# Cross-attention and ternary feed-forward: masked keys as the mean of the kept ones instead of a mask matmul

## The chip, the cores and the metric

The kernel runs on one core of a Trainium2 chip. The metric is the device time of one execution in microseconds: before, the median of three runs is 750.64 us (750.0 to 752.14). Smaller is better.

## The reference, cut to what matters

Inputs: x (8 batches, 512 rows, width 512), a context (8, 120 keys, 512), and an integer mask (8, 120); a key whose mask is 0 is dropped. All float32.

```
x = x + attention(layernorm(x), ctx)       # 16 heads of width 32
    q = (ln @ Wq + bq) / sqrt(32); k = ctx @ Wk + bk; v = ctx @ Wv + bv
    scores = where(mask == 0, -1e20, q . k)           # per head, 512 x 120
    out = softmax(scores) @ v, heads side by side, @ Wo + bo
x = x + ffn(layernorm(x))                  # inner width 2048
    three products with ternary weights (round(w / mean|w|)) and activations
    rounded to 127 steps of each row's maximum: down(silu(gate(x)) * up(x))
```

If every key of a batch is masked, all scores are equal and the softmax is uniform over the 120 keys.

## The kernel before, in words

The attention phase runs over 32 slots s = 0..31. A slot is one group of four heads (m = s % 4) of one batch (b = s // 4): 128 columns of q, k and v. The feed-forward phase follows, over 32 tiles of 128 rows. The order on each engine is written out by hand, one function `slot(s)` per engine; engines meet by semaphores, and each takes its instructions strictly in that order. The bracketed names below are the functions of the code.

TensorE in slot s: scores of slot s (`head_scores`, L701: for each of the four heads k_hi x q_hi, k_hi x q_lo, k_lo x q_hi, in four row groups of the array that run side by side, into four PSUM banks SC; then four mask matmuls, L713, each of one row that adds -2^66 at masked columns and twice that at the eight pad columns; each bank waits for the exponentials of the slot before); transpose of an x tile five ahead (`turn_x`, L664); a part of the output projection of tile s - 5 (`project_o`, L761, ten of its twelve matmuls); `turn_max` (L723), a transpose of the partial maxima; the last two of project_o; `value_product` of slot s - 1 (L741 the values, L745 the denominators, with a block of ones as stationary operand); `take_max` (L730), which subtracts the maxima from the scores in PSUM; `project_q` of slot s + 1 (L695); `project_kv` of slot s + 2 (L674 k, L677 v), straight from the loaded context `ctx_sb`. In slots 0 to 4 project_q stands ahead of turn_max and project_o is absent.

VectorE in slot s: the four `maxima` over keys (L1139) and a copy (L1143); the low part of x (L1111); `split_max` (L1147, L1150, L1155, which writes mm); the first sum; `attention_out` of slot s - 1 (L1162 to L1172); layer norm statistics of a tile seven ahead (`norm1`, L1097); then q_lo (L1116) of slot s + 1, and k_lo (L1122) and v_sb with its bias (`value_bias`, L1131) of slot s + 2, which end the slot.

ScalarE: rounds the high parts (q_hi L926, k_hi L919, xn_hi L912, att_hi L940), does the exponentials (L947), in slots 0 to 5 also the sums of |w| (L904).

GpSimd in slot s: `spread_max` (L566, writes spread, which take_max waits for); in slots 1 to 4 `low_wo` (L548); from slot 4 `residual` (L544, x_res); `low_att` (L556) of slot s - 1, which waits for att_hi; `rstd1_of` (L529, L531) and `norm1_apply` (L536, x_in) of a tile seven ahead.

SyncE issues nearly all DMAs. At the start: four x tiles, wq(0), ctx(0), wk(0), wv(0), bv, wk(1), wv(1), wq(1), then the mask row broadcast to 128 partitions, then further x tiles and weights. ctx(b) for b >= 2 is loaded in slot 4(b - 1). Before slot 0 VectorE makes mask_rows from the mask (L1238).

Of the kernel before, what the change touches and what calls it, by code (L numbers as in the profile page):

```python
# [123 lines left out]

def build(nc, x, ctx_t, mask_row, wq, wk, wv, wo, bq, bk, bv, bo, w_all, out):
    with ExitStack() as stack:
# [47 lines left out]
        v_sb = sb("v_sb", [P, 4, P])  # L174
        ctx_sb = sb("ctx_sb", [P, 2, KC, SK])
        region_p = cursor[0]
# [9 lines left out]
        att_lo = sb("att_lo", [P, 2, G, S], F32R)  # L186
        neg_in, _ = place("neg_in", [P, B, SK], I32, region_a)
        wq_sb, _ = place("wq_sb", [P, G, KC * P], F32, region_a + half_a)
# [14 lines left out]
        pick = sb("pick", [P, P], F32R)  # L203
        ones_row = sb("ones_row", [P, S], F32R)
        mask_rows = sb("mask_rows", [P, B, P], F32R)

# [53 lines left out]
        def sem(name):  # L260
# [48 lines left out]

        IDENT_DONE, POOL_SETUP = 10, 16  # L310

# [4 lines left out]
        def _(sp):  # L316
# [206 lines left out]
        def _(pool):  # L523
# [75 lines left out]
            nc.gpsimd.memset(w_sums[:], 0.0).then_inc(setup_pool, 1)  # L599
            nc.gpsimd.memset(k_hi[:, :, SK:P].bitcast(F32), 0.0).then_inc(setup_pool, 1)  # L600
            nc.gpsimd.memset(k_lo[:, :, SK:P].bitcast(F32), 0.0).then_inc(setup_pool, 1)
            nc.gpsimd.memset(ones_row[:].bitcast(F32), 1.0).then_inc(setup_pool, 1)
            nc.gpsimd.memset(mask_rows[:, :, SK:P].bitcast(F32), 2 * NEG).then_inc(setup_pool, 1)
            assert IDENT_DONE + 6 == POOL_SETUP
            rstd1_of(0)
# [3 lines left out]
            rstd1_of(2)  # L609
            rstd1_of(3)  # L610
            for n in (4, 5, 6):
                rstd1_of(n)
                norm1_apply(n)

            def slot(s):
                spread_max(s)
                if 1 <= s < 5:
                    low_wo(s - 1)
                if 4 <= s < 31:
                    residual(s - 4)  # L620
                if s == 30:
                    residual(27)
                if s == 31:
                    residual(28)
                if s >= 28:
                    norm2_root(Lin(s - 28), s - 28)
                    if s >= 29:
                        steps_of(Lin(s - 29), s - 29)
                    norm2_apply(s - 28, s % 2)
                if s > 0:  # L630
                    low_att(s - 1)
                if s + 7 < NS:
                    rstd1_of(s + 7)
                    norm1_apply(s + 7)
# [22 lines left out]
        def _(pe):  # L657
# [9 lines left out]
            def project_kv(s, where):  # L667
                b, m = s // G, s % G
                pe.wait_ge(ctx_loaded[b % 2], 16 * (b // 2 + 1))
                if s < G:  # L670
                    pe.wait_ge(wk_in[m], 16)
                    pe.wait_ge(wv_in[m], 16)
                for c in range(KC):
                    nc.tensor.matmul(where[:, 0:SK], wk_sb[:, m, c, :], ctx_sb[:, b % 2, c, :],  # L674
                                     start=(c == 0), stop=(c == KC - 1))
                for c in range(KC):
                    mm_ = nc.tensor.matmul(where[0:SK, 256:256 + P], ctx_sb[:, b % 2, c, :],  # L677
                                           wv_sb[:, m, c, :], start=(c == 0), stop=(c == KC - 1))
                mm_.then_inc(kv_proj, 1)
# [19 lines left out]
            def head_scores(s):  # L699

                b, four = s // G, s % 4  # L701
                pe.wait_ge(q_lo_out, s + 1)
                pe.wait_ge(k_lo_out, s + 1)
                for k, (k_part, q_part) in enumerate(((k_hi, q_hi), (k_hi, q_lo), (k_lo, q_hi))):
                    for hl in range(HG):
                        rows = slice(hl * DH, (hl + 1) * DH)
                        if k == 0 and s > 0:
                            pe.wait_ge(probs_out, (s - 1) * HG + hl + 1)
                        nc.tensor.matmul(SC[hl][:], k_part[rows, four, :], q_part[rows, :], start=(k == 0), stop=False,  # L709
                                         tile_position=(hl * DH, 0))  # L710
                for hl in range(HG):
                    row = slice(hl * DH, hl * DH + 1)
                    mm_ = nc.tensor.matmul(SC[hl][:], mask_rows[row, b, :], ones_row[row, :], start=False, stop=True,  # L713
                                           tile_position=(hl * DH, 0))
                mm_.then_inc(scores, 1)
# [18 lines left out]
            def value_product(s):  # L734
# [166 lines left out]
        def _(act):  # L901
# [13 lines left out]
            def projected_k(s, where):  # L915
                act.wait_ge(kv_proj, s + 1)
                if s >= 4:
                    act.wait_ge(scores, s - 3)
                nc.scalar.activation(k_hi[:, s % 4, 0:SK], where[:, 0:SK], ACT.Identity, bias=bk_sb[:, s % G:s % G + 1])\  # L919
                    .then_inc(k_hi_out, 1)  # L920
# [169 lines left out]
        def _(dve):  # L1090
# [29 lines left out]
            def split_k(s, where):  # L1120
                dve.wait_ge(k_hi_out, s + 1)
                nc.vector.scalar_tensor_tensor(out=k_lo[:, s % 4, 0:SK], in0=where[:, 0:SK],  # L1122
                                               scalar=bk_sb[:, s % G:s % G + 1],
                                               in1=k_hi[:, s % 4, 0:SK].bitcast(F32), op0=ALU.add, op1=ALU.subtract)\
# [117 lines left out]
            dve.wait_ge(bv_in, 16)  # L1242
            split_k(0, OX)
# [7 lines left out]
            def slot(s):  # L1251
# [159 lines left out]
```

## Time and profile before

| | us |
|---|---|
| median of three runs | 750.64 (750.0 to 752.14) |
| the profiled execution | 750.01 |
| its span, first to last instruction | 748.2 |
| TensorE busy | 719.2 (96%) |
| VectorE busy | 570.4 (76%) |
| ScalarE busy | 490.1 (66%) |
| GpSimd busy | 300.2 (40%) |

The attention phase takes a little over half of the span, the feed-forward phase the rest. In the names below PE is TensorE's matmuls, PEld its weight loads, DVE VectorE, ACT ScalarE, POOL GpSimd. A line such as L1139 is a line of the kernel before. Several instructions of one kind in a row are merged in a timeline ("x4"); the bracket at the end of a row is the idle time ahead of it and what ended it.

### The profile page before, as it was taken

Reading aid. Unit: us, or ns where it says so; the run is one execution under the profiler, and the core shown is the slowest. Engines: PE = TensorE matmul, PEld = TensorE weight load, DVE = VectorE, ACT = ScalarE, POOL = GpSimd, SP = SyncE. Lnnn points to the kernel's source line nnn. Section 1 sums busy time; section 2 is a strip of 40 time slices with the busy share of each in tenths; the row PEclk is TensorE's granted clock in tenths of the full one; section 3 lists DMA queues with packets and bytes.
Section 4 is the critical chain, followed back from the end, with each engine's and each line's share of the span. In section 5 each row is a group of like instructions: output and inputs, shape, how many; then the busy total and the mean of one; then the engine's idle time right before and its main releaser. Section 6 shows DMA issues by size and latency. Waiting matters only on the chain.

```text
span 748.2 us, 13425 instructions
## 1 busy us (share of the span) xinstructions
PE 719.2 (96%) x4146; PEld 409.6 (55%) x4146; DVE 570.4 (76%) x1235; ACT 490.1 (66%) x680; POOL 300.2 (40%) x340
## 2 busy tenths in 40 slices
PE   5789989999999999999998999999999999999997
PEld 4655557667676676766654444444444444444443
DVE  6788767777777777766776688888888888888874
ACT  2688535555555555554554678888888777887873
POOL 4545745465554655532555122333223332233300
PEclk9999999999999999999999999999999999999999
DMA  9868333535444353446377355655555555555542
GB/s 317 325 239 291 103 122 118 164 109 164 127 140 145 124 169 112 127 129 252 99 234 240 92 139 148 147 142 122 139 147 147 139 124 137 148 146 140 127 103 81
DMA packets 126790, 116.32 MB, mean 155 GB/s; under 512 B 87967, under 2 KB 88991, under 8 KB 126743
## 3 DMA queue, kind: packets, MB, share of 16 engines
q1 hardware_dynamic: 126455, 115.72, 52.5%
q8 instruction: 26, 0.43, 0.2%
q14 instruction: 21, 0.17, 0.1%
q10 hardware_dynamic: 288, 0.00, 0.0%
HBM read 72.18 MB, written 23.07 MB: 127 GB/s over the span
## 4 chain that ended last, share of the span: by engine, by line
PE 80%; DVE 6%; POOL 6%; ACT 4%; issue 4%; DMA 0%; POOLq 0%; DVEq 0%; ACTq 0%
PE bank L846 12%; PE bank L830 12%; PE bank L832 12%; PE bank L695 12%; PE bank L761 10%; PE bank L741 3%; PE bank L674 3%; PE bank L709 3%; PE bank L677 3%; PE bank L745 3%; DVE part L1139 2%; PE bank L664 2%; PE bank L730 2%; POOL x_in L536 1%; ACT hid L1035 1%
## 5 line engine op out<-in xcount | busy, mean ns | idle before, releaser
L830 PE MATMUL bank<-w_tern,xq_b 128*128 128x512 bf16 x512 | 194.0, 379 | 2.9 <-DVE hid L1301 2.2
L832 PE MATMUL bank<-w_tern,xq_b 128*128 128x512 bf16 x512 | 194.0, 379 | 0.0
L846 PE MATMUL bank<-w_tern,hid_t 128*128 128x512 bf16 x512 | 129.8, 379 | 0.0
L1028 ACT ACTIVATE gate<-bank,s_gu 128x512 f32<-128x512 f32 x128 | 86.4, 677 | 54.1 <-PE bank L832 53.5
L947 ACT ACTIVATE probs<-bank 128x512 f32<-128x512 f32 x128 | 66.1, 604 | 85.2 <-PE bank L730 85.2
L1301 DVE TENSOR_TENSOR hid<-bank,gate 128x512 f32<-128x512 f32 x128 | 88.1, 688 | 37.7 <-ACT gate L1028 35.2
L572 POOL TENSOR_TENSOR ve<-mv,consts 128x1 f32<-128x1 f32 x32 | 6.1, 189 | 216.8 <-DVE mv L1188 216.8
L1304 DVE TENSOR_REDUCE hmax<-hid 128x1 f32<-128x512 f32 x128 | 87.8, 686 | 4.4
L830 PEld LDWEIGHTS bank<-w_tern,xq_b 128*128 128x128 bf16 x512 | 50.0, 98 | 69.2 <-issue 11.6
L1035 ACT ACTIVATE hid<-hid,consts,hq 128x1024 f32<-128x1024 f32 x62 | 76.5, 1235 | 13.7 <-DVE hq L1318 13.7
L1139 DVE TRANSPOSE_TENSOR_REDUCE part<-bank 128x16 f32<-128x512 f32 x128 | 80.3, 685 | 6.4 <-PE bank L713 6.4
L846 PEld LDWEIGHTS bank<-w_tern,hid_t 128*128 128x128 bf16 x512 | 50.0, 98 | 60.2
L832 PEld LDWEIGHTS bank<-w_tern,xq_b 128*128 128x128 bf16 x512 | 50.0, 98 | 57.1
L556 POOL TENSOR_TENSOR att_lo<-rden,att_hi 128x512 fp32r<-128x512 f32 x32 | 41.2, 1288 | 88.0 <-ACT att_hi L940 88.0
L1043 ACT ACTIVATE hid_q<-hid,consts 128x1024 bf16<-128x1024 f32 x62 | 71.2, 1148 | 2.5
L580 POOL TENSOR_SCALAR z<-xl,mv,rstd 128x512 f32<-128x512 f32 x32 | 66.5, 2078 | 0.1
L536 POOL TENSOR_SCALAR x_in<-x_in,mv,rstd 128x512 f32<-128x512 f32 x28 | 58.2, 2080 | 2.9
L566 POOL TENSOR_TENSOR spread<-mm,near 128x512 fp32r<-128x512 f32 x32 | 33.5, 1047 | 60.7 <-DVE mm L1155 60.7
L912 ACT ACTIVATE xn_hi<-bank 128x512 fp32r<-128x512 f32 x32 | 19.2, 598 | 40.2 <-PE bank L664 40.1
L1162 DVE TRANSPOSE_TENSOR_REDUCE rden<-bank 128x16 f32<-128x512 f32 x32 | 22.9, 717 | 26.4 <-PE bank L745 26.4
L761 PE MATMUL bank<-wo_hi,att_lo 128*128 128x512 f32 x128 | 41.6, 414 | 0.3 <-POOL att_lo L556 0.3
L1116 DVE SCALAR_TENSOR_TENSOR q_lo<-bank,bq_sb,q_hi 128x512 fp32r<-128x512 f32 x32 | 24.0, 749 | 23.0 <-ACT q_hi L926 23.0
(110 smaller groups left out, 1293.9 us busy)
## 6 DMA issues: line engine op xcount, KB each, us to landing
w_abs<-in_w_all SPq DMA_DIRECT2D x24, 512.0 KB, 5.1
w_raw<-in_w_all SPq DMA_DIRECT2D x24, 512.0 KB, 5.3
x_in<-in_x SPq DMA_DIRECT2D x32, 256.0 KB, 3.0
x_res<-in_x SPq DMA_DIRECT2D x32, 256.0 KB, 3.3
x_d<-x SPq DMA_DIRECT2D x32, 256.0 KB, 2.1
xl<-x_d SPq DMA_DIRECT2D x32, 256.0 KB, 2.7
x_b<-x_d SPq DMA_DIRECT2D x32, 256.0 KB, 3.2
out_y<-y_out SPq DMA_DIRECT2D x32, 256.0 KB, 2.0
```

What stands on the lines that cost most here:

```text
L580: nc.gpsimd.tensor_scalar(z[:, two, :], xl[:, four, :], mv2[:, four, 0:1], rstd2[:, four:four + 1], ALU.subtract, ALU.mult).then_inc(z_out, 1)
L695: mm_ = nc.tensor.matmul(where[:], w_part[:, m, c, :], x_part[b % 2][:, c, :], start=(k == 0 and c == 0), stop=(k == 2 and c == KC - 1))
L761: mm_ = nc.tensor.matmul(where[:], a_part[:, b % 2, m, j * P:(j + 1) * P], w_part[:, m, :], start=(k == 0), stop=(k == len(O_PARTS) - 1))
L830: nc.tensor.matmul(gates[:], xq_b[:, four, c, :], w_tern[:, unit_place(u), c, :], start=(c == 0), stop=(c == KC - 1))
L832: mm_ = nc.tensor.matmul(ups[:], xq_b[:, four, c, :], w_tern[:, unit_place(FU + u), c, :], start=(c == 0), stop=(c == KC - 1))
L846: mm_ = nc.tensor.matmul(YB[two][:], hid_t[:, four, quarter * KC + c, :], w_tern[:, unit_place(2 * FU + quarter), c, :], start=(quarter == ...
L1028: nc.scalar.activation(gate[:, u % 2, :], (where or GB[u % 2])[:], ACT.Silu, scale=s_gu[:, four, 0:1])\
L1035: nc.scalar.activation(hid[:, two, cols], hid[:, two, cols], ACT.Identity, scale=hq[:, two:two + 1], bias=consts[:, 5:6]).then_inc(hid_rou ...
L1043: nc.scalar.activation(hid_q[:, two, cols], hid[:, two, cols], ACT.Identity, bias=consts[:, 2:3]).then_inc(hid_cast, 1)
L1139: nc.vector.tensor_reduce(part[:, hl, 0, :], SC[hl][:].rearrange("p (j r) -> p j r", r=32), AX_X, ALU.max, apply_transpose=True).then_inc( ...
L1301: nc.vector.tensor_tensor(hid[:, two, cols], (where or UB[u % 2])[:], gate[:, u % 2, :], ALU.mult)\
L1304: nc.vector.tensor_reduce(hmax4[:, two, u:u + 1], hid[:, two, cols], AX_X, ALU.max, apply_absolute_value=True).then_inc(hid_max, 1)
```

## The change

The mask no longer enters the scores by a matmul. The context, padded from 120 to 128 rows, is multiplied by 0 at masked rows (`mask_ctx`, GpSimd) into a second tile `ctx_k`; then the mean of the kept rows is put in their place (`mean_ctx`, VectorE). So masked and pad keys have the score of the mean context, which is not above the greatest kept score. Their rows in V are zero (`value_bias` multiplies by keep_key; `mask_bias` on GpSimd makes a bias that is zero there), and so are their rows in the stationary operand of the denominators' matmul, `keep_head`. A batch without a kept key has all 120 rows kept in V and denominators, with a context of zero in K.

`mask_ctx(b)` stands in GpSimd's slot 4(b - 1) + 1 behind the residual and ahead of low_att, `mask_bias(b)` at the same place one slot later, `mean_ctx(b)` at the end of VectorE's slot 4(b - 1) + 1; those of batch 0 stand before slot 0. The mask is loaded twice, as rows and as columns, right behind wk(0). The columns of k_hi, k_lo and of k's matmuls are 128 instead of 120. Four memsets on GpSimd go.

```diff
 # SyncE, start
             load_wk(0)
+            sp.dma_start(mask_in_rows[:].rearrange("p b n -> p (b n)"), mask_row.broadcast_to([P, B * P]))\
+                .then_inc(mask_in, 16)
+            sp.dma_start(mask_in_cols[:], mask_col).then_inc(mask_in, 16)
             load_wv(0)
...
-            sp.dma_start(neg_in[:].rearrange("p b n -> p (b n)"), mask_row.broadcast_to([P, B * SK])).then_inc(mask_in, 16)
 # GpSimd
+            def mask_ctx(b):
+                if b > 0:
+                    pool.wait_ge(masked_out, b * 2)
+                pool.wait_ge(drop_out, 1)
+                nc.gpsimd.tensor_scalar(keep[:], drop[:, b, :], -1.0, 1.0, ALU.mult, ALU.add).then_inc(masked_out, 1)
+                pool.wait_ge(masked_out, b * 2 + 1)
+                pool.wait_ge(ctx_loaded[b % 2], 16 * (b // 2 + 1))
+                if b >= 2:
+                    pool.wait_ge(kv_proj, (b - 1) * G)
+                nc.gpsimd.tensor_tensor(ctx_k[:, b % 2], ctx_sb[:, b % 2], keep[:].unsqueeze(1).broadcast_to([P, KC, P]),
+                                        ALU.mult).then_inc(masked_out, 1)
+            def mask_bias(b):
+                if b == 0:
+                    pool.wait_ge(bv_in, 16)
+                    pool.wait_ge(keep_step, 5)
+                else:
+                    pool.wait_ge(v_out, b * G)
+                nc.gpsimd.tensor_scalar(bv_kept[0:SK, :], bv_sb[0:SK, :], keep_key[0:SK, b:b + 1], 0.0,
+                                        ALU.mult, ALU.add).then_inc(bv_out, 1)
...
             rstd1_of(3)
+            mask_ctx(0)
+            mask_bias(0)
             for n in (4, 5, 6):
...
                     residual(s - 4)
+                b = s // G + 1
+                if s % G == 1 and b < B:
+                    mask_ctx(b)
+                if s % G == 2 and b < B:
+                    mask_bias(b)
 # TensorE
-                pe.wait_ge(ctx_loaded[b % 2], 16 * (b // 2 + 1))
+                pe.wait_ge(ctx_out, (b + 1) * KC)
...
-                    nc.tensor.matmul(where[:, 0:SK], wk_sb[:, m, c, :], ctx_sb[:, b % 2, c, :],
+                    nc.tensor.matmul(where[:, 0:P], wk_sb[:, m, c, :], ctx_k[:, b % 2, c, :],
...
-                for hl in range(HG):
-                    row = slice(hl * DH, hl * DH + 1)
-                    mm_ = nc.tensor.matmul(SC[hl][:], mask_rows[row, b, :], ones_row[row, :], start=False, stop=True,
-                                           tile_position=(hl * DH, 0))
...
-                    mm_ = nc.tensor.matmul(DEN[hl * DH:(hl + 1) * DH, :], ones[0:SK, 0:DH],
+                    mm_ = nc.tensor.matmul(DEN[hl * DH:(hl + 1) * DH, :], keep_head[0:SK, s // G, :],
 # VectorE
-                nc.vector.tensor_tensor(v_sb[0:SK, s % 4, :], where[0:SK, 256:256 + P],
-                                        bv_sb[0:SK, m * P:(m + 1) * P], ALU.add).then_inc(v_out, 1)
+                b = s // G
+                dve.wait_ge(bv_out, b + 1)
+                nc.vector.scalar_tensor_tensor(out=v_sb[0:SK, s % 4, :], in0=where[0:SK, 256:256 + P],
+                                               scalar=keep_key[0:SK, b:b + 1], in1=bv_kept[0:SK, m * P:(m + 1) * P],
+                                               op0=ALU.mult, op1=ALU.add).then_inc(v_out, 1)
+            def mean_ctx(b):
+                dve.wait_ge(masked_out, b * 2 + 2)
+                nc.vector.tensor_reduce(ctx_sum[:], ctx_k[:, b % 2, :, 0:SK], AX_X, ALU.add).then_inc(mean_step, 1)
+                dve.wait_ge(mean_step, b * 2 + 1)
+                nc.vector.tensor_scalar(ctx_mean[:], ctx_sum[:], per_kept[:, b:b + 1], 0.0, ALU.mult, ALU.add)\
+                    .then_inc(mean_step, 1)
+                dve.wait_ge(mean_step, b * 2 + 2)
+                for c in range(KC):
+                    nc.vector.scalar_tensor_tensor(out=ctx_k[:, b % 2, c, :], in0=drop[:, b, :], scalar=ctx_mean[:, c:c + 1],
+                                                   in1=ctx_k[:, b % 2, c, :], op0=ALU.mult, op1=ALU.add)\
+                        .then_inc(ctx_out, 1)
...
                 split_x(n, SC[n])
+            dve.wait_ge(mask_in, 32)
+            nc.vector.tensor_scalar(drop[:], mask_in_rows[:], 0.0, 1.0, ALU.is_equal, ALU.mult).then_inc(drop_out, 1)
+            dve.wait_ge(drop_out, 1)
+            nc.vector.tensor_reduce(kept[:], drop[:, :, 0:SK], AX_X, ALU.add).then_inc(keep_step, 1)
...
+            nc.vector.reciprocal(per_kept[:], kept[:]).then_inc(kept_out, 1)
+            dve.wait_ge(kept_out, 2)
+            mean_ctx(0)
+            dve.wait_ge(keep_step, 5)
+            nc.vector.tensor_copy(keep_head[:], keep_key[:].unsqueeze(2).broadcast_to([P, B, DH])).then_inc(keep_step, 1)
             norm1(4)
             low_wq(1)
-            dve.wait_ge(mask_in, 16)
-            nc.vector.tensor_scalar(mask_rows[:, :, 0:SK], neg_in[:], 0.0, NEG, ALU.is_equal, ALU.mult)\
-                .then_inc(mask_out, 1)
...
                     value_bias(s + 2, where)
+                if s % G == 1 and s // G + 1 < B:
+                    mean_ctx(s // G + 1)
```

The dots in VectorE's start stand for five steps on tiles of 128 x 8: keep_key and kept, each set to "all kept" in a batch without a kept key.

## Rows read from the trace of the kernel before

**Rows 1.** Windows: stretch, length, busy PE, PEld, DVE, ACT, POOL, granted clock, DMA share, GB/s.
```profile
29.60:33.50 3.90, 3.84 (x22) 3.36 (x22) 1.94 (x4) 2.06 (x4) 1.67 (x4) 0.61 0.91 363
...
100.00:104.50 4.50, 1.89 (x23) 1.35 (x16) 3.68 (x10) 0.13 (x2) 3.34 (x4) 1.00 0.00 0
...
133.18:144.95 11.77, 11.77 (x82) 7.93 (x82) 8.99 (x20) 6.51 (x10) 6.36 (x7) 1.00 0.45 136
```

**Rows 2.** The chain of waits in a settled slot: start, length (us), what.
```profile
162.30 0.23 PE bank L713 x4
...
165.45 0.27 PE bank L723
...
171.40 0.88 PE bank L674 x8
172.28 0.88 PE bank L677 x8
```

**Rows 3.** The timeline of the same slot, VectorE and GpSimd: start, length (us), instructions, idle.
```profile
162.09 0.28 DVE L1131 TENSOR_TENSOR v_sb<-bank,bv_sb 120x128 f32<-120x128 f32 x1
...
162.59 2.51 DVE L1139 TRANSPOSE_TENSOR_REDUCE part<-bank 128x16 f32<-128x512 f32 x4 [0.22 <-PE bank L713]
...
163.13 2.08 POOL L536 TENSOR_SCALAR x_in<-x_in,mv,rstd 128x512 f32<-128x512 f32 x1
...
165.13 0.20 DVE L1143 COPY part<-part 128x64 f32<-128x64 f32 x1
...
167.72 1.28 POOL L544 TENSOR_TENSOR x_res<-x_res,bo_sb 128x512 f32<-128x512 f32 x1
...
172.72 1.29 POOL L556 TENSOR_TENSOR att_lo<-rden,att_hi 128x512 fp32r<-128x512 f32 x1 [3.73 <-ACT att_hi L940]
```

**Rows 4.** The chain of waits in slots 1 to 3.
```profile
44.03 1.29 POOL wo_lo L548
...
49.54 1.03 POOL spread L566
...
59.83 1.03 POOL spread L566
```

**Rows 5.** The timeline of slots 1 and 2.
```profile
44.70 2.50 DVE L1139 TRANSPOSE_TENSOR_REDUCE part<-bank 128x16 f32<-128x512 f32 x4
...
48.07 0.27 PE L723 MATMUL bank<-ident,part 128*128 128x128 f32 x1
...
48.92 0.25 DVE L1155 SCALAR_TENSOR_TENSOR mm<-m_all,is_low,m_hi 128x32 fp32r<-128x32 f32 x1
...
54.78 0.28 DVE L1131 TENSOR_TENSOR v_sb<-bank,bv_sb 120x128 f32<-120x128 f32 x1
```

**Rows 6.** Groups of VectorE instructions by line and shape: total us, mean ns.
```profile
L1304 DVE TENSOR_REDUCE hmax<-hid 128x1 f32<-128x512 f32 x128 | 87.8, 686 | 4.4
L1139 DVE TRANSPOSE_TENSOR_REDUCE part<-bank 128x16 f32<-128x512 f32 x128 | 80.3, 685 | 6.4 <-PE bank L713 6.4
...
L1122 DVE SCALAR_TENSOR_TENSOR k_lo<-bank,bk_sb,k_hi 128x120 fp32r<-128x120 f32 x32 | 11.0, 343 | 24.1 <-ACT k_hi L919 24.1
```

**Rows 7.** The timeline before slot 0.
```profile
10.11 2.61 DVE L1111 TENSOR_TENSOR xn_lo<-bank,xn_hi 128x512 fp32r<-128x512 f32 x4
...
15.97 0.65 DVE L1238 TENSOR_SCALAR mask_rows<-neg_in 128x960 fp32r<-128x960 int32 x1
...
17.13 1.05 PE L674 MATMUL bank<-ctx_sb,wk_sb 128*128 128x120 f32 x8
```

**Rows 8.** The timeline at the end of slot 4, VectorE beside GpSimd.
```profile
77.38 1.28 POOL L556 TENSOR_TENSOR att_lo<-rden,att_hi 128x512 fp32r<-128x512 f32 x1
...
78.08 0.63 DVE L1143 COPY part<-part 128x64 f32<-128x64 f32 x1
...
79.55 2.08 POOL L536 TENSOR_SCALAR x_in<-x_in,mv,rstd 128x512 f32<-128x512 f32 x1
...
80.38 0.25 DVE L1155 SCALAR_TENSOR_TENSOR mm<-m_all,is_low,m_hi 128x32 fp32r<-128x32 f32 x1
```

More of the change, by code:

```diff
@@ L122, in unit_place, with build @@
     return (8, 10, 4, 6, 9, 11, 5, 7, 0, 1, 2, 3)[u]
-def build(nc, x, ctx_t, mask_row, wq, wk, wv, wo, bq, bk, bv, bo, w_all, out):
+def build(nc, x, ctx_t, mask_row, mask_col, wq, wk, wv, wo, bq, bk, bv, bo, w_all, out):
     with ExitStack() as stack:
@@ L174, in build @@
         v_sb = sb("v_sb", [P, 4, P])
-        ctx_sb = sb("ctx_sb", [P, 2, KC, SK])
+        ctx_sb = sb("ctx_sb", [P, 2, KC, P])
+        ctx_k = sb("ctx_k", [P, 2, KC, P])
         region_p = cursor[0]
@@ L186, in build @@
         att_lo = sb("att_lo", [P, 2, G, S], F32R)
-        neg_in, _ = place("neg_in", [P, B, SK], I32, region_a)
+        mask_in_rows, at = place("mask_in_rows", [P, B, P], I32, region_a)
+        mask_in_cols, at = place("mask_in_cols", [P, B], I32, at)
+        assert at <= region_a + half_a
         wq_sb, _ = place("wq_sb", [P, G, KC * P], F32, region_a + half_a)
@@ L203, in build @@
         pick = sb("pick", [P, P], F32R)
-        ones_row = sb("ones_row", [P, S], F32R)
-        mask_rows = sb("mask_rows", [P, B, P], F32R)
+        drop = sb("drop", [P, B, P])
+        keep = sb("keep", [P, P])
+        keep_key = sb("keep_key", [P, B])
+        keep_head = sb("keep_head", [P, B, DH])
+        kept = sb("kept", [P, B])
+        none_kept = sb("none_kept", [P, B])
+        per_kept = sb("per_kept", [P, B])
+        ctx_sum = sb("ctx_sum", [P, KC])
+        ctx_mean = sb("ctx_mean", [P, KC])
+        bv_kept = sb("bv_kept", [P, D])
         region_h = cursor[0]
@@ L308, in build @@
             sem("spread_out"), sem("res_out"), sem("rstd2_step"), sem("s_gu_out"))
-        IDENT_DONE, POOL_SETUP = 10, 16
+        IDENT_DONE, POOL_SETUP = 10, 12
         block = stack.enter_context(nc.Block())
@@ L599, in _ @@
             nc.gpsimd.memset(w_sums[:], 0.0).then_inc(setup_pool, 1)
[L600 to L604, printed above, removed]
+            assert IDENT_DONE + 2 == POOL_SETUP
             rstd1_of(0)
@@ L673, in project_kv @@
                 for c in range(KC):
-                    nc.tensor.matmul(where[:, 0:SK], wk_sb[:, m, c, :], ctx_sb[:, b % 2, c, :],
+                    nc.tensor.matmul(where[:, 0:P], wk_sb[:, m, c, :], ctx_k[:, b % 2, c, :],
                                      start=(c == 0), stop=(c == KC - 1))
                 for c in range(KC):
-                    mm_ = nc.tensor.matmul(where[0:SK, 256:256 + P], ctx_sb[:, b % 2, c, :],
+                    mm_ = nc.tensor.matmul(where[0:SK, 256:256 + P], ctx_sb[:, b % 2, c, 0:SK],
                                            wv_sb[:, m, c, :], start=(c == 0), stop=(c == KC - 1))
@@ L708, in head_scores @@
                             pe.wait_ge(probs_out, (s - 1) * HG + hl + 1)
-                        nc.tensor.matmul(SC[hl][:], k_part[rows, four, :], q_part[rows, :], start=(k == 0), stop=False,
-                                         tile_position=(hl * DH, 0))
-                for hl in range(HG):
-                    row = slice(hl * DH, hl * DH + 1)
-                    mm_ = nc.tensor.matmul(SC[hl][:], mask_rows[row, b, :], ones_row[row, :], start=False, stop=True,
-                                           tile_position=(hl * DH, 0))
+                        mm_ = nc.tensor.matmul(SC[hl][:], k_part[rows, four, :], q_part[rows, :], start=(k == 0),
+                                               stop=(k == 2), tile_position=(hl * DH, 0))
                 mm_.then_inc(scores, 1)
@@ L773, in _ @@
             pe.wait_ge(setup_pool, POOL_SETUP)
-            pe.wait_ge(mask_out, 1)
+            pe.wait_ge(keep_step, 6)
             pe.wait_ge(pick_out, 1)
@@ L918, in projected_k @@
                     act.wait_ge(scores, s - 3)
-                nc.scalar.activation(k_hi[:, s % 4, 0:SK], where[:, 0:SK], ACT.Identity, bias=bk_sb[:, s % G:s % G + 1])\
+                nc.scalar.activation(k_hi[:, s % 4, :], where[:, 0:P], ACT.Identity, bias=bk_sb[:, s % G:s % G + 1])\
                     .then_inc(k_hi_out, 1)
@@ L1121, in split_k @@
                 dve.wait_ge(k_hi_out, s + 1)
-                nc.vector.scalar_tensor_tensor(out=k_lo[:, s % 4, 0:SK], in0=where[:, 0:SK],
+                nc.vector.scalar_tensor_tensor(out=k_lo[:, s % 4, :], in0=where[:, 0:P],
                                                scalar=bk_sb[:, s % G:s % G + 1],
-                                               in1=k_hi[:, s % 4, 0:SK].bitcast(F32), op0=ALU.add, op1=ALU.subtract)\
+                                               in1=k_hi[:, s % 4, :].bitcast(F32), op0=ALU.add, op1=ALU.subtract)\
                     .then_inc(k_lo_out, 1)
@@ L1234, in _ @@
                 split_x(n, SC[n])
+            dve.wait_ge(mask_in, 32)
+            nc.vector.tensor_scalar(drop[:], mask_in_rows[:], 0.0, 1.0, ALU.is_equal, ALU.mult).then_inc(drop_out, 1)
+            dve.wait_ge(drop_out, 1)
+            nc.vector.tensor_reduce(kept[:], drop[:, :, 0:SK], AX_X, ALU.add).then_inc(keep_step, 1)
+            nc.vector.tensor_scalar(keep_key[:], mask_in_cols[:], 0.0, 1.0, ALU.not_equal, ALU.mult).then_inc(keep_step, 1)
+            dve.wait_ge(keep_step, 1)
+            nc.vector.tensor_scalar(none_kept[:], kept[:], float(SK), 1.0, ALU.is_equal, ALU.mult).then_inc(keep_step, 1)
+            nc.vector.tensor_scalar(kept[:], kept[:], -1.0, float(SK), ALU.mult, ALU.add).then_inc(keep_step, 1)
+            dve.wait_ge(keep_step, 4)
+            nc.vector.tensor_tensor(keep_key[:], keep_key[:], none_kept[:], ALU.max).then_inc(keep_step, 1)
+            nc.vector.tensor_tensor(kept[:], kept[:], none_kept[:], ALU.max).then_inc(kept_out, 1)
+            dve.wait_ge(kept_out, 1)
+            nc.vector.reciprocal(per_kept[:], kept[:]).then_inc(kept_out, 1)
[3 more added lines that the diff above has]
+            nc.vector.tensor_copy(keep_head[:], keep_key[:].unsqueeze(2).broadcast_to([P, B, DH])).then_inc(keep_step, 1)
             norm1(4)
             low_wq(1)
-            dve.wait_ge(mask_in, 16)
-            nc.vector.tensor_scalar(mask_rows[:, :, 0:SK], neg_in[:], 0.0, NEG, ALU.is_equal, ALU.mult)\
-                .then_inc(mask_out, 1)
             dve.wait_ge(setup_pool, POOL_SETUP)
             split_q(0, DEN)
-            dve.wait_ge(bv_in, 16)
             split_k(0, OX)
@@ L1375, in _ @@
             finish(Lin(NS - 1), (NS - 1) % 4, (NS - 1) % 2)
-_ARRAYS = ("x", "ctx_t", "mask_row", "wq", "wk", "wv", "wo", "bq", "bk", "bv", "bo", "w_all")
+_ARRAYS = ("x", "ctx_t", "mask_row", "mask_col", "wq", "wk", "wv", "wo", "bq", "bk", "bv", "bo", "w_all")
 def kernel(**inputs):
@@ L1391 @@
     w_all = np.stack(packed).reshape(UNITS, P, 2, CW).transpose(0, 2, 1, 3).reshape(CHUNKS, P, CW)
+    ctx, mask = (np.concatenate([t, t[:, :P - SK]], axis=1) for t in (a["ctx_1024"], a["mask_BxS2_ik0"]))
     arrays = {
         "x": a["x"],
-        "ctx_t": a["ctx_1024"].transpose(0, 2, 1).reshape(B, KC, P, SK).transpose(0, 2, 1, 3),
-        "mask_row": a["mask_BxS2_ik0"].reshape(1, B * SK),
+        "ctx_t": ctx.transpose(0, 2, 1).reshape(B, KC, P, P).transpose(0, 2, 1, 3),
+        "mask_row": mask.reshape(1, B * P), "mask_col": mask.T,
         "wo": a["L0_xattn_Wo"],
```

5 lines of the change are left out of this document (3 added, 2 removed).

## The prediction

> **What bounds the kernel now.** I read the table of windows first, then the chain of waits in one slot of the attention phase, then the timeline of the same slot, and last chain and timeline of the first slots. In a settled slot TensorE is busy for 11.77 us of 11.77, VectorE for 8.99, GpSimd for 6.36 [rows 1]: by shares TensorE is the bound and the others have 2.8 and 5.4 us to spare. The chain [rows 2] is all TensorE, and the four mask matmuls (L713) hold 0.23 us of it. But the timeline shows a second path exactly as long. VectorE starts the four maxima when the scores end (162.59), needs 2.51 us, then copies, and TensorE's transpose L723 stands at 165.45 in the chain: 162.59 + 2.51 + about 0.25 for the copy and two hand-overs is 165.35, a tenth before TensorE gets there. Ahead of the maxima VectorE was idle for only 0.22 us, having just finished v_sb [rows 3]. So between the end of the scores and L723 both engines are full. Whatever is put on VectorE right before the maxima comes out as time.
>
> In slots 1 to 4 another loop holds. Chain: wo_lo on GpSimd from 44.03, then att_lo, rstd and x_in, then spread at 49.54 and the next spread at 59.83 [rows 4], 10.29 us a slot, GpSimd with hardly a gap from wo_lo to spread. There the scores are not on the path, but everything new on GpSimd is. VectorE's mm is ready at 49.17, 0.37 us before spread(2) [rows 5]: that is all the slack VectorE has there.
>
> Sums are made against the profiled execution: 748.2 us span, 750.0 us its time, 0.6 us below the median of 750.64.
>
> **The change part by part.**
>
> *Mask matmuls.* One group of four costs 0.23 us per slot [rows 2]. For the VectorE path to gain as much, v_sb must be done earlier, and it gets longer: it turns from two-operand (0.28 us at 128 columns, [rows 3]) into a scalar_tensor_tensor, which is k_lo's form (0.343 us at 120 columns, [rows 6]), and k_hi and k_lo grow from 120 to 128 columns, about 0.01 us each. That is +0.08 us on a path with 0.22 us of idle, so about 0.2 us are left: I take 0.21. Maxima that follow plain slots number 20 from slot 6 to 31 (26 less the six below): 4.2 us; with slots 0, 1 and 5, where the chain also runs through TensorE, 4.6 us gained. Bounds: 0.14 (idle less growth) to 0.23 us a slot, 3.2 to 5.3 us over these 23.
>
> *mean_ctx(b) on VectorE*, at the end of slots 1, 5, ... 25, behind v_sb and ahead of the next maxima. Its parts: a reduction of 480 elements, 480/512 of L1304's 686 ns, 0.65 us [rows 6]; a tiny tensor_scalar, at most the 0.25 us of mm [rows 5], 0.2 taken; four scalar_tensor_tensor of 128 columns, SBUF only, between mm's 0.25 (32 columns) and k_lo's 0.34 (120 columns, from PSUM): 0.33 each. Back to back they start 0.08 us before the one ahead ends (the four maxima, 685 ns each, take 2.51 [rows 3, 6]), so 0.25 each, 1.0 for four. With two hand-overs 1.9 us; bounds 1.5 (0.2 each, small ops short) and 2.4 (no overlap). In the six settled slots the masked context has long been made (GpSimd, next part), so there is no wait in it; but of the 1.9 only the 0.22 idle are covered, and v_sb's growth comes on top: 1.9 + 0.08 - 0.22 = 1.75 us. TensorE's turn_x and ten of project_o go ahead, then L723 waits and nothing behind it (value products, take_max, project_q) can pass, in order as it is. It is not made up later, TensorE having no idle time. 6 x 1.75 = 10.5 us (bounds 8.2 to 13.6).
>
> *mask_ctx and mask_bias on GpSimd.* keep: a quarter of x_res's 1.28 or of x_in's 2.08 us [rows 3], 0.32 to 0.52, 0.5 taken; the product over 512 columns between spread's 1.03 [rows 4] and 1.28, 1.2 taken; 1.75 us with the hand-over. mask_bias has x_in's form and width: 2.05 us (1.28 if it runs as x_res does). In settled slots both stand behind x_res, where GpSimd then waits 3.73 us for att_hi [rows 3]: hidden, and without that cover 1.8 or 2.0 us would fall on att_lo, which nobody wants before the batch is complete. The context load is issued a slot earlier than its reader and is not late.
>
> In slots 1 and 2 there is no such cover. Slot 1: wo_lo(0) ends at 45.32 [rows 4], mask_ctx(1) at 47.07; only then mean_ctx(1) can start on VectorE, where maxima(2) were due at 44.70 [rows 5]. Reduction to 47.75; the small op is held by att_lo on GpSimd until 48.35 (a copy was held so, 0.63 us, while att_lo ran, [rows 8]); multiply-adds to 49.6. Maxima(2) are 4.9 us late; L723 stood at 48.07 [rows 5], 0.6 after its input, so it and mm are 4.3 late, and spread(2) 4.0 us (3.4 without the hold). Slot 2: one period after 44.03, wo_lo(1) ends at 55.60; mask_bias(1) to 57.65; v_sb(4) waits for it, where it ran at 54.78 [rows 5]: 2.9 late. TensorE's turn_x and project_q stand behind v_sb(4), so L723 and mm are as late: spread(3) is 2.6 us later still. Bounds of both together: 4.0 (short GpSimd forms) to 8.0.
>
> *Clock.* TensorE idles some 4 us in each of these two slots. Behind a lull of like kind at 27 to 29.6 the granted clock was 0.61 from 29.6 to 33.5 [rows 1], a mix of the 1.2 and 2.4 GHz levels, which cost 3.9 x 0.39 = 1.5 us; after the 2.6 us stall of slot 7, in the midst of full work, it stayed at 1.00 [rows 1]. I count one such fall in slots 1 to 3, 1.5 us (0 to 3.0), and none in the settled slots, whose 1.75 us stalls lie as slot 7's did.
>
> *Start.* VectorE is done with split_x at 12.72. Then drop (0.69, as the old mask_rows 0.65 for 960 columns, [rows 7]), the count of kept keys (960 elements, 1.25 by L1304), four small dependent steps (0.7): 15.4; mask_ctx(0) runs beside from 13.4 to 15.2; mean_ctx(0) to 17.3. project_kv(0) began at 17.13, so it waits 0.3; keep_head and norm1(4), now behind mean_ctx(0), push GpSimd's x_in(4) and with it x_in(5), which turn_x(5) waits for: 0.8 us taken, 0.3 to 2.5. The two mask loads pass wv and the later weights on SP's queue by two issues; their readers are later.
>
> *Wider k.* k's matmuls go from 120 to 128 columns, the shape the v half already streams; both take 0.88 us per eight [rows 2]: nothing to 0.06 us a slot, 0.3 us in all taken (0 to 1.8). Denominators keep their shape. The feed-forward phase is untouched.
>
> Sum: -4.6 + 10.5 + 4.0 + 2.6 + 1.5 + 0.8 + 0.3 = +15.1; 750.0 + 15.1 = 765.
>
> **The rivals.**
> 1. *The additions run in idle time* (faster). VectorE's 2.8 and GpSimd's 5.4 us per slot are more than any addition, and then only the matmuls count: -0.22 x 29 = -6.4, 744 us. It is decided by where the idle time lies: it needs 1.9 us ahead of the maxima, and there are 0.22 [rows 3]. 6%.
> 2. *Short additions.* Multiply-adds at 0.2, short GpSimd forms, no clock loss: -5.3 + 8.2 + 4.0 + 0.4 = +7.3, 757 us. For it: each of these prices comes from a neighbouring form. 14%; another 3% for within 0.3%, where slots 1 and 2 are made up as well.
> 3. *The multiply-adds are held by GpSimd.* A VectorE copy that met GpSimd's att_lo took 0.63 us for a usual 0.20 [rows 8, 3]. In settled slots mean_ctx's multiply-adds would start at 163.3 beside x_in, which runs from 163.13 to 165.21 [rows 3]; held to its end they lose 1.9 us more, six times: 11 us, 776 us. Against it: mm, of the same kind, took its 0.25 us in the middle of an x_in [rows 8]. 9%. The Trainium skill's GPSIMD Engine Reference, section Key points, speaks for it: the two engines share SBUF interfaces, with contention from VectorE instructions of two SBUF inputs, as these are. By that rule the sum would be 776; the trace agrees for two-operand work on GpSimd and not for x_in.
> 4. *The clock falls after every stall*: six times 1.5 more, 774 us. Against it the stall of slot 7. 7%.
>
> **How the numbers follow.** Forecast 61%, around 765 (759 to 771, as the bounds of its terms won't all fall on one side). The range takes in rival 2 and reaches to rival 4: 756 to 774, with faster, the held case and the tails outside. A run of this kernel tells 0.3%, 2.3 us, from no change. Faster by more: rival 1, 6%. Within: 3%. Slower: 91%.
>
> **What would show it.** Right: settled slots of 11.55 us with every fourth near 13.5, L723 waiting there on part with mean_ctx ahead of it on VectorE; spread(2) and spread(3) 4.0 and 6.6 us later against spread(1); v_sb(4) waiting for bv_kept; no change from the first gate matmul on. Wrong: no idle time of TensorE at those places, multiply-adds above 0.5 us, or a granted clock under 1.00 in settled slots.

## The result and the profile after

The changed kernel takes 778.24 us (median of four runs, 775.33 to 779.6), the kernel before 751.39 us beside it (750.0 to 753.01): a ratio of 1.0345, 95% interval 1.0317 to 1.0373. It is slower, as forecast, but by 26.9 us at the medians where 15.1 were forecast, and outside the range. The traces compared here are of executions of 779.6 and 750.0 us, the longest of the four after and the shortest of the four before, 29.6 apart.

First the table of windows of the changed kernel (columns as in [rows 1]: stretch, length, busy times, granted clock third from the end).

```profile
53.00:57.00 4.00, 3.69 (x17) 0.78 (x17) 2.17 (x7) 0.00 (x0) 1.05 (x1) 0.50 0.42 160
...
102.91:106.91 4.00, 4.00 (x22) 0.79 (x20) 1.42 (x6) 0.00 (x0) 2.94 (x3) 0.58 0.41 136
116.27:120.27 4.00, 4.00 (x14) 3.12 (x13) 0.69 (x1) 0.60 (x1) 0.00 (x0) 0.57 0.00 0
209.00:212.84 3.84, 3.84 (x22) 0.80 (x21) 1.29 (x4) 0.00 (x0) 2.94 (x3) 0.60 0.53 149
212.84:224.53 11.69, 11.60 (x79) 7.74 (x78) 9.05 (x20) 6.51 (x10) 5.70 (x6) 1.00 0.27 94
```

Every stretch of 4 us in it but the last begins behind a wait of TensorE, and in each of the four the granted clock is 0.50 to 0.60 with TensorE busy for nearly all of it: it works at the lower of its levels (1.2 GHz) for most of that time. The second and the fourth lie behind a settled mean, the third behind slot 7's own wait; [rows 1] had 1.00 over a whole settled slot.

Now the timeline of the changed kernel, one fence for its four places in order of time: before slot 0, slots 1 and 2, the end of the settled slot 13 with its mean and the transpose of slot 14, and the plain slot 16. Each row is start, length, engine, line; the bracket is the idle time ahead of it and what ended it.

```profile
12.46 0.68 DVE L1288 TENSOR_SCALAR drop<-mask_in_rows 128x1024 f32<-128x1024 int32 x1
13.18 1.15 DVE L1290 TENSOR_REDUCE kept<-drop 128x8 f32<-128x960 f32 x1
...
17.77 1.16 PE L714 MATMUL bank<-ctx_k,wk_sb 128*128 128x128 f32 x8 [0.35 <-DVE ctx_k L1182]
...
46.84 1.30 POOL L584 TENSOR_TENSOR ctx_k<-ctx_sb,keep 128x512 f32<-128x512 f32 x1
...
48.10 1.30 POOL L572 TENSOR_TENSOR att_lo<-rden,att_hi 128x512 fp32r<-128x512 f32 x1
48.17 0.65 DVE L1176 TENSOR_REDUCE ctx_sum<-ctx_k 128x4 f32<-128x480 f32 x1 [2.14 <-POOL ctx_k L584]
...
48.86 0.56 DVE L1178 TENSOR_SCALAR ctx_mean<-ctx_sum,per_kept 128x4 f32<-128x4 f32 x1
...
53.31 0.48 PE L759 MATMUL bank<-ident,part 128*128 128x128 f32 x1 [3.79 <-DVE part L1195]
...
62.54 0.69 POOL L593 TENSOR_SCALAR bv_kept<-bv_sb,keep_key 120x512 f32<-120x512 f32 x1
...
63.34 0.35 DVE L1169 SCALAR_TENSOR_TENSOR v_sb<-bank,keep_key,bv_kept 120x128 f32<-120x128 f32 x1 [1.49 <-POOL bv_kept L593]
...
202.95 0.64 DVE L1176 TENSOR_REDUCE ctx_sum<-ctx_k 128x4 f32<-128x480 f32 x1
...
203.62 0.23 DVE L1178 TENSOR_SCALAR ctx_mean<-ctx_sum,per_kept 128x4 f32<-128x4 f32 x1
203.71 2.10 POOL L552 TENSOR_SCALAR x_in<-x_in,mv,rstd 128x512 f32<-128x512 f32 x1
203.89 1.53 DVE L1182 SCALAR_TENSOR_TENSOR ctx_k<-drop,ctx_mean,ctx_k 128x128 f32<-128x128 f32 x4
...
205.34 2.50 DVE L1191 TRANSPOSE_TENSOR_REDUCE part<-bank 128x16 f32<-128x512 f32 x4
...
208.12 0.33 PE L759 MATMUL bank<-ident,part 128*128 128x128 f32 x1 [2.32 <-DVE part L1195]
...
230.98 2.08 POOL L552 TENSOR_SCALAR x_in<-x_in,mv,rstd 128x512 f32<-128x512 f32 x1
232.75 0.35 DVE L1195 COPY part<-part 128x64 f32<-128x64 f32 x1
```

In the settled slot the forecast's mechanism is plain: mean_ctx fills VectorE from 202.95 to 205.34, 2.39 us; only then the maxima start, and TensorE's transpose (L759, [rows 2] had it as L723) has waited 2.32 us for them. What was not forecast stands directly behind: the stretch from 209.00 at clock 0.60.

The start of GpSimd's spread marks the slots (as in [rows 4]). Slot by slot, after less before, the 29.5 us of span are: before spread(1) 1.2; from spread(1) to spread(3) 7.2 (4.0 and 3.2); the six intervals in which a settled mean_ctx stands ahead of the maxima 13.0 (13.6 to 14.1 each instead of 11.6 to 11.8); the intervals behind five of these, 9.1 (four of 13.2 to 13.5 instead of 11.77, and one of 17.59 instead of 14.58, in which slot 7's wait lies); all plain slots together -1.9; behind spread(31) 1.0. The last is a fall of the clock as well: at the start of the feed-forward phase TensorE begins its first gate matmul behind 2.08 us of idle time (0.73 in the kernel before), and from 423.84 to 427.84 the granted clock is 0.59. Of all eight traces here only this one and e1's have such a fall (e1 0.59 from 424 to 428); they take 357.9 and 358.5 us from spread(31) to the end, the other six 356.7 to 357.1.

### The profile page after: what moved, and what is told of

Read it like the earlier page. It is cut to its first block, busy times and chain, and to the rows that moved or that the text cites. A ratio compares the mean times of both kernels' runs of the same rounds, so it can differ in the third digit from the quotient of the medians.

```text
span 777.7 us, 13290 instructions
## 1 busy us (share of the span) xinstructions
PE 728.3 (94%) x4018; PEld 406.7 (52%) x4018; DVE 591.8 (76%) x1291; ACT 488.7 (63%) x680; POOL 317.3 (41%) x360
## 4 chain that ended last, share of the span: by engine, by line
PE 73%; DVE 15%; issue 4%; POOL 4%; ACT 3%; DMA 2%; SPq 0%; DVEq 0%; POOLq 0%; ACTq 0%
PE bank L882 14%; PE bank L866 14%; PE bank L868 14%; PE bank L735 11%; DVE part L1191 8%; PE bank L777 4%; PE bank L797 3%; PE bank L781 3%; PE bank L714 3%; PE bank L717 3%; PE bank L766 2%; ACT k_hi L955 1%; DMA x_d<-x 1%; DVE v_sb L1169 1%; PE bank L759 1%
```

## The experiments

**e1, TensorE kept at work while it waits.** Nine matmuls without use, into a bank that is overwritten next, ahead of the transpose in the slots with a settled mean. All else is the changed kernel.

```diff
                     project_o(s - 5 if s < 31 else 27, OX, 0, 10)
+                if s % G == 2 and 6 <= s < 28:
+                    pe.wait_ge(den_step, (s - 1) * 4)
+                    for _ in range(9):
+                        nc.tensor.matmul(PV[:], wq_hi[:, 0, 0, :], wq_hi[:, 0].rearrange("p c n -> p (c n)"),
+                                         start=True, stop=True)
```

> The changed kernel with nine idle-time matmuls (128x128 by 512 columns, into the PV bank, overwritten by the next value product) between the ten matmuls of project_o and turn_max in slots 6, 10, 14, 18, 22 and 26, where TensorE now stands still for 2.3 us because mean_ctx is ahead of the maxima on VectorE. Nine at 0.23 us fill 2.1 us of it; mean_ctx itself is untouched. Theory A (the standstill makes the granted clock fall to about 0.6 for the 3.8 us after it, and the value products, denominators and take_max then run at the 1.2 GHz level): the clock stays at 1.00 there, the value products take 1.0 us again instead of 1.87, and about 1.5 us a slot comes back in five or six slots: 7 to 9 us, 770 us against 778. Theory B (the 1.5 us are lost to something else in those slots, such as GpSimd's spread or the DMA): no change or slower, 778 to 780.

Measured: 771.75 us (768.97 to 772.98), ratio 1.025, interval 1.0216 to 1.0284. Timeline of its slot 10, and the window behind:

```profile
153.42 2.23 PE L836 MATMUL bank<-wq_hi 128*128 128x512 f32 x9
155.90 0.33 PE L759 MATMUL bank<-ident,part 128*128 128x128 f32 x1 [0.25 <-DVE part L1200]
```

```profile
155.00:159.00 4.00, 3.75 (x27) 1.24 (x25) 3.02 (x9) 0.00 (x0) 1.77 (x2) 1.00 0.10 38
```

The transpose still stands behind the maxima and the mean slots still take 13.7 to 14.1 us; but the clock stays at 1.00, and the intervals behind them fall from 13.2 to 13.5 back to 11.5 to 11.9. The ratio falls by 0.0095, some 7 us. So that part of the loss is the clock behind the wait, not anything that the mean itself delays. Behind slot 7's own wait, which was not filled, the clock fell here too (15.93 there instead of 14.58).

**e2, the copy of the maxima as a two-operand maximum.**

```diff
-                nc.vector.tensor_copy(part[:, :, 1, :], part[:, :, 0, :]).then_inc(part_out, 1)
+                nc.vector.tensor_tensor(part[:, :, 1, :], part[:, :, 0, :], part[:, :, 0, :], ALU.max).then_inc(part_out, 1)
```

> The changed kernel with VectorE's copy of the partial maxima written as a two-operand maximum of the same tile with itself; same shape, same place. Theory A (in plain settled slots the copy, 0.35 us instead of 0.20, is held by GpSimd's x_in until that ends, and this takes back most of what the removed mask matmuls gave; a two-operand instruction is not held by x_in, as mm was not): the instruction takes about 0.25 us, plain slots fall from 11.72 to about 11.55 us, which is 2 to 3 us over some 15 slots: 775.5 against 778. Theory B (TensorE's own path, not the copy, sets the plain slots): the copy gets shorter and nothing else moves, 778.

Measured: 774.2 us (774.06 to 774.45), ratio 1.0291, interval 1.0267 to 1.0315. Timeline of a plain slot:

```profile
229.46 2.08 POOL L552 TENSOR_SCALAR x_in<-x_in,mv,rstd 128x512 f32<-128x512 f32 x1
231.22 0.23 DVE L1195 TENSOR_TENSOR part<-part 128x64 f32<-128x64 f32 x1
```

Beside the same x_in the step takes 0.23 us where the changed kernel's copy took 0.35, and plain slots go from 11.72 to 11.57. So the copy, not TensorE or the scores, kept the gain from the plain slots. Not all of the 0.5% is that: of the 5.1 us between the two traces the plain slots are some 1.2, and the rest is mostly falls of the clock that were absent here: behind one of the five means (1.7), before spread(1) and behind spread(31) (1.0 each).

**e3, no mean in batches 1 to 7.** The masked columns of k keep zeros there; everything on GpSimd stays.

```diff
-                if s % G == 1 and s // G + 1 < B:
-                    mean_ctx(s // G + 1)
```

> The changed kernel without mean_ctx in batches 1 to 7: masked keys there keep a zero context in K instead of the mean; all else, the work on GpSimd included, stays. Theory A (mean_ctx ahead of the maxima costs 13 us of waiting and 9 of lower clock in the six settled slots and some 3 in slot 2): 778 less about 25, 752 to 754; the granted clock stays at 1.00 in settled slots. Theory B (a large part of the loss is GpSimd's mask work, or the wider k and v_sb): 758 or more.

Measured: 753.54 us (750.68 to 754.25), ratio 1.0008, interval 0.9992 to 1.0025. A window of one slot's length in the settled slots:

```profile
200.00:211.72 11.72, 11.62 (x79) 7.73 (x78) 9.02 (x20) 6.53 (x10) 6.34 (x7) 1.00 0.41 128
```

The six intervals that had been 13.6 to 14.1 are 11.45 to 11.72 here. Without seven mean_ctx the change costs nothing that can be measured: they, with what follows from them, are the whole net loss. What the mask matmuls gave back is spent on the start (1.2 us), on slots 1 and 2 and on the copy. Slots 1 and 2 are still 3.1 us longer than in the kernel before: mask_ctx(1) makes spread(2) late on GpSimd, TensorE waits 1.79 us for it and goes on at clock 0.64, and in slot 2 V waits 1.50 us for bv_kept.

**e4, batch 1's steps a slot earlier.** mask_ctx(1), mean_ctx(1) and mask_bias(1) all in slot 0, bv_kept in two buffers.

```diff
                 spread_max(s)
+                if s == 0:
+                    mask_ctx(1)
...
-                if s % G == 1 and b < B:
+                if s % G == 1 and 2 <= b < B:
                     mask_ctx(b)
...
+                    if s == 0:
+                        mean_ctx(1)
                     split_k(s + 2, where)
```

> The changed kernel with the three steps of batch 1 moved ahead: mask_ctx(1) behind spread in GpSimd's slot 0, mask_bias(1) at the end of that slot (two buffers for the masked bias), mean_ctx(1) in VectorE's slot 0 ahead of k_lo, where VectorE waited 2.6 us. Theory A (slots 2 and 3 are 7.2 us longer because these steps stand on the path of GpSimd and VectorE in slots 1 and 2): spread(2) and spread(3) come at 10.3 us intervals again, and 6 to 7 us come back: 771 to 772. Theory B (the early loop has other work as late, such as the sums of the weights on ScalarE or the lower clock by itself): 3 us or less.

Measured: 771.72 us (771.49 to 771.89), ratio 1.0259, interval 1.0235 to 1.0284. Slots 2 and 3 are back at 10.28 us, which gives the 7.2 us of these two slots back; but the mean now makes slot 0 late. Its timeline:

```profile
35.49 2.23 POOL L552 TENSOR_SCALAR x_in<-x_in,mv,rstd 128x512 f32<-128x512 f32 x1
35.58 1.49 DVE L1187 SCALAR_TENSOR_TENSOR ctx_k<-drop,ctx_mean,ctx_k 128x128 f32<-128x128 f32 x4
...
37.64 0.66 PE L709 MATMUL bank<-ident,x_in 128*128 128x128 f32 x4 [1.76 <-DVE v_sb L1174]
```

TensorE waits 1.76 us for V behind the mean, and slot 0 takes 12.50 us instead of 10.70. The expected total came out, but partly by other terms: the clock stayed up in four places where it had fallen (behind slot 7's wait, behind two of the settled means, and at the start of the feed-forward phase), and fell in two where it had not (before slot 0, and in slot 26).

**e6, half of the multiply-adds.** Two of mean_ctx's four are left out in batches 1 to 7 (half of the columns of the masked keys keep zeros), so that the step has the size that was forecast for all of it.

```diff
-                for c in range(KC):
+                for c in range(KC if b == 0 else 2):
                     nc.vector.scalar_tensor_tensor(out=ctx_k[:, b % 2, c, :], in0=drop[:, b, :], ...
```

> In batches 1 to 7 two of the four multiply-adds of mean_ctx are left out (half of the columns of ctx_k keep zeros for the masked keys); the place is the changed kernel's. The step then takes about 1.7 us, the size that was predicted for all of it (1.75), and TensorE's standstill ahead of the maxima is about 1.65 us instead of 2.3. Theory A (the failed step is the size: at the predicted size the clock would have held, as it did in every slot of the kernel before): mean slots 13.35, the slots behind them 11.7, about 765 us. Theory B (a standstill there lowers the clock at the predicted size too, so the clock step failed by itself): mean slots 13.35 and the slots behind them 13.1 to 13.4 as in the changed kernel, about 773 us. Between (some of the slots fall): 768 to 770.

Measured: 768.88 us (766.71 to 769.85), ratio 1.0223, interval 1.0195 to 1.0251: between the two theories, as the last case of the expectation put it. Timeline and windows:

```profile
204.27 0.33 PE L759 MATMUL bank<-ident,part 128*128 128x128 f32 x1 [1.79 <-DVE part L1195]
```

```profile
204.77:208.77 4.00, 4.00 (x28) 1.84 (x27) 2.96 (x8) 1.39 (x3) 2.96 (x3) 1.00 0.45 136
253.37:257.37 4.00, 4.00 (x22) 0.80 (x20) 1.88 (x6) 0.00 (x0) 2.95 (x3) 0.60 0.35 128
```

The two windows lie behind the same wait in slots 14 and 18, 1.79 us long each time: behind the one the clock is 1.00, behind the other 0.60. So neither theory A nor theory B is right as put. The same wait in the same place lowers the clock in some cases and not in others. Over the eight traces of this study, the granted clock in the 4 us from half a microsecond after the wait's end:

| TensorE waits | us | traces | lowered (0.57 to 0.65) |
|---|---|---|---|
| for the maxima behind a settled mean | 2.30 to 2.35 | after, e2, e4 | 12 of 15 |
| the same, slot 26, where no x_in runs | 1.93 to 1.95 | after, e2, e4 | 1 of 3 |
| the same with half the multiply-adds | 1.79 to 1.80 | e6 | 2 of 5 |
| the same, slot 26 | 1.40 | e6 | 0 of 1 |
| in slot 7, for w_mean | 2.62 to 2.71 | all eight | 4 of 8 |
| in slot 0, for spread | 2.02 | all eight | 4 of 8 |

In two of the four traces without a fall in slot 0 (e1 and e4) the clock had just been low, 0.62 and 0.70 behind the wait ahead of it.

**e5, the same computation with each cost moved.** mean_ctx's reduce and scale stand behind norm1, where VectorE was idle 0.74 us; its four multiply-adds are two GpSimd operations one slot later, in the wait for att_hi; batch 1 is made in slot 0; the copy is e2's.

```diff
+            def fill_ctx(b):
+                pool.wait_ge(mean_step, b * 2 + 2)
+                nc.gpsimd.tensor_tensor(ctx_fill[:], drop[:, b, :].unsqueeze(1).broadcast_to([P, KC, P]),
+                                        ctx_mean[:].unsqueeze(2).broadcast_to([P, KC, P]), ALU.mult).then_inc(fill_out, 1)
+                pool.wait_ge(fill_out, b)
+                nc.gpsimd.tensor_tensor(ctx_k[:, b % 2], ctx_k[:, b % 2], ctx_fill[:], ALU.add).then_inc(ctx_out, 1)
...
                 if s % G == 2 and 2 <= b < B:
+                    fill_ctx(b)
                     mask_bias(b)
...
                     norm1(s + 7)
+                if s == 0:
+                    mean_ctx(1)
+                elif s % G == 1 and 2 <= s // G + 1 < B:
+                    mean_ctx(s // G + 1)
                 if 5 <= s < NS - 1:
                     split_q(s + 1, PJ)
...
-                if s % G == 1 and s // G + 1 < B:
-                    mean_ctx(s // G + 1)
```

> The computation is the changed kernel's in full. Of batches 2 to 7, mean_ctx's reduce and scale stand behind norm1 and ahead of split_q, where VectorE idles 0.74 us, and the four multiply-adds have become two GpSimd operations in the next slot (mean times drop into a buffer of its own, then added to ctx_k), ahead of mask_bias; batch 1's steps all stand in slot 0, with bv_kept in two buffers; the copy of the maxima is a two-operand maximum. Theory A (the time went into the standstill ahead of the maxima, what followed from it in the clock, the late V of slots 1 to 3, and the copy that GpSimd's x_in holds): nothing of TensorE's chain waits for the mean any more, plain slots 11.57 us, mean slots 11.6 to 12.1, slots 1 to 3 at 10.3, no slot with a lowered clock; about 748 us (745 to 752) against 751.4 to 752.7 of the kernel before, from -0.2 x 26 for the scores, +1.1 for the start, up to +0.4 x 7 for the seven means. Theory B (the mean costs by its being there, since GpSimd and VectorE hold each other up whatever the place): the means still cost 1.5 us and more each, 762 or more. Theory C (reduce and scale ahead of split_q make the next scores late, and the clock still falls behind them): mean slots at 12.7 and slots of 12.5 behind them, 758 to 762.

Measured: 749.06 us (747.14 to 751.58, 12 runs) against 750.93 (17 runs), ratio 0.9972, interval 0.9954 to 0.999: a little faster than the kernel before. Timeline of slots 7 and 14, and two windows:

```profile
104.10 0.66 PE L720 MATMUL bank<-ident,x_in 128*128 128x128 f32 x4 [2.64 <-DVE w_mean L1343]
...
193.39 1.05 POOL L601 TENSOR_TENSOR ctx_fill<-drop,ctx_mean 128x512 f32<-128x512 f32 x1
...
194.51 1.30 POOL L604 TENSOR_TENSOR ctx_k<-ctx_k,ctx_fill 128x512 f32<-128x512 f32 x1
...
195.96 1.13 PE L730 MATMUL bank<-ctx_k,wk_sb 128*128 128x128 f32 x8
```

```profile
104.60:108.60 4.00, 4.00 (x14) 3.09 (x13) 0.69 (x1) 0.60 (x1) 0.00 (x0) 0.57 0.00 0
191.15:203.07 11.92, 11.81 (x85) 7.66 (x77) 8.99 (x20) 6.52 (x10) 9.33 (x9) 1.00 0.44 132
```

Theory A holds: slots 1 to 3 at 10.3 us, plain slots and those with reduce and scale at 11.5 to 11.7, no lowered clock behind a mean. The interval with the two GpSimd operations is 11.92: the sum is ready at 195.81 and k's matmuls, which need it, start at 195.96, some 0.3 late. Here the fall behind slot 7's wait came (16.24 instead of 14.58), 1.7 us that the trace of the kernel before does not have. So, with its steps moved and with e2's copy, the change gains 0.3%: its cost lay in where the steps stood and on which engine. This run moves several things at once; what each is worth is read from e2, e3 and e4.

## Why the prediction was wrong, step by step

The direction was right, and the forecast's two largest terms came at their places and in their order. What was not in it is a term of 9.1 us that it had put at none.

| step | forecast | trace |
|---|---|---|
| start | 0.8 | 1.2 |
| slots 1 and 2, with one fall of the clock | 4.0 + 2.6 + 1.5 = 8.1 | 7.2 |
| six settled means | 10.5 | 13.0 |
| clock in settled slots | 0 | 9.1, of which some 1.6 belong to slot 7's own wait |
| scores less growth, and wider k | -4.3 | -1.9 |
| from spread(31) on | 0 | 1.0, a fall of the clock |

**The step that failed is the clock: "none in the settled slots, whose 1.75 us stalls lie as slot 7's did".** [rows 1] held one wait with a fall behind it (slot 0) and one without (slot 7). I took the second as a property of its place. (The stretch cited, 100.00 to 104.50, ends only 0.7 us behind the end of that wait at 103.79; the clock from 104.29 to 108.29 was 1.00 too, so the reading was true of that one execution.) The table of the waits shows that it was one outcome of two: in four of the eight traces the clock fell behind slot 7's wait as well, and in four it did not fall behind slot 0's. Executions of one and the same kernel differ in this way too: of 17 of the kernel before, the ten with a mean granted clock of 0.995 to 0.998 took 749.99 to 750.97 us, the seven with 0.991 to 0.993 took 752.14 to 754.96.

Five settled means of six were followed by a fall, each near 1.5 us, as the forecast had priced it from [rows 1]. e1 takes these falls away without taking the wait away, and gets 7 us. Rival 4 named this mechanism and priced it at 9.0 us, 774 in all; it got 7% because a single row spoke against it. e6 shows that the step fails by itself: with the 1.75 us of the forecast, the clock still fell behind two of five.

**mean_ctx was mis-sized, 2.39 us for 1.9.** Reduce and scale were right (0.67 and 0.27 from start to start, for 0.65 and 0.2). The four multiply-adds take 1.45 us to the next start for 1.0. Where no x_in runs (slot 25), they take 1.06:

```profile
355.95 1.14 DVE L1182 SCALAR_TENSOR_TENSOR ctx_k<-drop,ctx_mean,ctx_k 128x128 f32<-128x128 f32 x4
...
357.01 2.50 DVE L1191 TRANSPOSE_TENSOR_REDUCE part<-bank 128x16 f32<-128x512 f32 x4
```

So 0.4 us come with the x_in that starts 0.18 us ahead of them; the longest of all is 746 ns, the median 346. That is rival 3's place at a fifth of its price: the first multiply-add is held, and the others run through beside x_in. In each of the five slots with an x_in mean_ctx is 0.49 us over its forecast, 0.4 of it from this; five times 0.49 is 2.45 of the 2.5 us between 10.5 and 13.0.

**The gain of the scores came where nothing took it.** In slots 27 to 30, where GpSimd has no x_in left, the gain is 0.22 to 0.25 us, as forecast. In the plain slots before them it is 0.05: with v_sb and the scores done earlier, the copy falls inside x_in and is held to its end, at 233.10 where x_in ends at 233.06. In the kernel before the copy began 0.08 us ahead of x_in's end [rows 3], and paid nothing. [rows 8] had such a held copy; the forecast used that row for the multiply-adds and not for the copy whose start it moved. e2 settles it.

**Slots 1 and 2** came as put: reduce from 48.17 (forecast from 47.07, on a clock that starts 1.2 us earlier), the small operation held by att_lo (0.56 us), TensorE's transpose behind a wait of 3.79 us, V waiting for bv_kept, then one fall of the clock (0.50 from 53 to 57). mask_bias was mis-sized, 0.69 us for 2.05, so V waits 1.49 us instead of 2.9; the total is 0.9 us under the forecast. e4 gives these 7.2 us back. **The start** was in its range: k's first matmuls wait 0.35 us for 0.3. keep_key's tiny step took 0.68 us beside GpSimd's ctx_k; the forecast had no such hold there. **The feed-forward phase** did not change, but for the fall of the clock at its start.

## What to carry to other kernels

A wait of TensorE, where it is the bound, can have a second price, the lower clock behind it, and one execution shows one outcome of it: where the trace holds both a fall and none behind like waits, count the falls with a chance, not as none. Before putting work on an engine with idle time, find where in its loop that time lies: 0.9 us fitted behind norm1, while 2.4 us ahead of the maxima cost 13 us and the clock. When an edit moves an instruction earlier, look at what the neighbour engine does at its new place.

## What the runs showed of the hardware

The price of a hold between VectorE and GpSimd goes by the forms of both instructions. Beside x_in a copy of one operand took 0.35 us and ended with it; a two-operand maximum of the same 64 columns, wholly inside x_in, took 0.23. Beside att_lo, an operation of two SBUF tensors, the copy took 0.63 [rows 8] and e2's maximum 0.60 (from 85.66, att_lo from 84.85 to 86.17). The Trainium skill, SBUF — State Buffer, section "SBUF: two separate sides", says that whichever of the two engines starts first keeps the shared pair of ports for its whole instruction and that the other blocks, for VectorE work in a two-port mode or with two SBUF inputs. The copy beside x_in, if it counts as such work, agrees (held to 0.04 us after x_in's end), and so does the maximum beside att_lo; the maximum at 231.22, within an x_in from 229.46 to 231.54, does not. Why the first multiply-add loses 0.4 us to an x_in that has just begun, and the next three nothing, stays open; it was not tried.

GpSimd's price is not set by an instruction's name and width: a tensor_scalar over 512 columns took 2.08 us with two per-partition operands (x_in) and 0.69 with one and a constant (bv_kept). The two also differ in their operations (subtract and multiply, multiply and add) and a little in partitions (128 and 120); which of these makes the difference was not tried. Groups by line of the changed kernel, total us and mean ns:

```profile
L552 POOL TENSOR_SCALAR x_in<-x_in,mv,rstd 128x512 f32<-128x512 f32 x28 | 58.4, 2087 | 2.9
...
L593 POOL TENSOR_SCALAR bv_kept<-bv_sb,keep_key 120x512 f32<-120x512 f32 x8 | 5.5, 688 | 0.6 <-DVE keep_key L1296 0.6
```

The forecast had taken x_in's price for bv_kept by its name and width.
